# Two-layer gated graph network on one core: two half blocks of chunk 1 moved to the phase of row 2, a held block one place later, transposes in tile order

### What does this kernel compute?

```python
def _ggc(x, adj, W, wih, whh, bih, bhh):
    m = adj @ (x @ W)
    gi = m @ wih.T + bih
    gh = x @ whh.T + bhh
    i_r, i_z, i_n = jnp.split(gi, 3, axis=-1)
    h_r, h_z, h_n = jnp.split(gh, 3, axis=-1)
    r = jax.nn.sigmoid(i_r + h_r)
    z = jax.nn.sigmoid(i_z + h_z)
    n = jnp.tanh(i_n + r * h_n)
    return (1.0 - z) * n + z * x

h = jax.nn.relu(_ggc(x, adj, W1, wih1, whh1, bih1, bhh1))
x = _layernorm(x + jax.nn.relu(_ggc(h, adj, W2, wih2, whh2, bih2, bhh2)))
```

### Which lines change?

Blocks (6, 1) and (7, 1) were S blocks of four units in the phases of rows 6 and 7. Parts 0 and 1 of both are now L blocks, on the banks "rz", in the phase of row 2 (index 3 in `PHASES`), and only parts 2 and 3 stay S units. In the phase of row 3 the order `OSHO...` becomes `OSOH...`: the H block comes after one more O block. The 512 columns of a half are numbered in tile order (j, p) and no longer (p, j): the transposes of `h_keep` and the last turn read 128 columns beside one another and no longer every fourth one; the host lays `adj` and `x` out to match. The number of loads and of products stays.

```diff
--- before.py
+++ after.py
@@ -29,11 +29,12 @@
 
 
 
-PHASES = ["OOOOOOOD", "OOOLOLOLOLOLLDS", "OOHLOLOLOLODS", "OOHOSOODS", "OSHOSOODS", "OSHOSEODS", "OSHSESEOEEDS",
+PHASES = ["OOOOOOOD", "OOOLOLOLOLOLLDS", "OOHLOLOLOLODS", "OOHOSLOLODS", "OSOHSOODS", "OSHOSEODS", "OSHSESEOEEDS",
           "OSHSESESEEDS", "ESHSESESEEDSES", "EEEEEHEEEEEEEE"]
 
-AHEAD = {1: [(r, (0, 1), "rz" if r % 2 else "n") for r in range(2, 8)],
-         2: [(r, (2, 3), "shared" if r % 2 else "rz") for r in range(4, 8)]}
+AHEAD = {1: [(r, 0, (0, 1), "rz" if r % 2 else "n") for r in range(2, 8)],
+         2: [(r, 0, (2, 3), "shared" if r % 2 else "rz") for r in range(4, 8)],
+         3: [(r, 1, (0, 1), "rz") for r in range(6, 8)]}
 
 EARLY = {5: [(1, 2, "rz")],
          6: [(0, 3, "rz"), (0, 4, "rz"), (2, 3, "n"), (2, 4, "n")],
@@ -68,8 +69,9 @@
         row = phase if phase < N1 else None
         q, halves = ROWS[phase] if phase < N1 else (NB, (0, 1))
         early, ahead = iter(EARLY.get(phase, [])), iter(AHEAD.get(phase, []))
-        done = [k for p in AHEAD if p < phase for r, parts, _ in AHEAD[p] if r == q for k in parts]
-        chunk = {"O": q + 1, "S": 1 if len(done) == NQ else 0}
+        done = [(c, k) for p in AHEAD if p < phase for r, c, parts, _ in AHEAD[p] if r == q for k in parts]
+        left = iter([[k for k in range(NQ) if (c, k) not in done] for c in range(q)])
+        chunk = {"O": q + 1, "S": -1}
         for kind in order:
             def place(of, c, parts, run, pair=None, held=None):
                 for n, k in enumerate(parts):
@@ -91,8 +93,11 @@
 
                 place(0, 0, (0, 1) if row == 0 else (3,), ("O", row), held=(0, 1) if row == 0 else (2,))
             if kind == "S" and q:
-                place(q, chunk["S"], [k for k in mine if chunk["S"] or k not in done], ("S", row))
-                chunk["S"] += 1
+                parts = []
+                while not parts:
+                    parts = next(left)
+                    chunk["S"] += 1
+                place(q, chunk["S"], parts, ("S", row))
             if kind == "S" and not q:
                 place(0, 0, (2,), ("S", row))
             if kind == "H":
@@ -103,8 +108,8 @@
                 of, c, pair = next(early)
                 place(of, c, (0, 1, 2, 3), ("E", of, pair, phase), pair)
             if kind == "L":
-                of, parts, pair = next(ahead)
-                place(of, 0, parts, ("L", of, phase), pair)
+                of, c, parts, pair = next(ahead)
+                place(of, c, parts, ("L", of, phase, c), pair)
     members = {}
     for n, u in enumerate(places):
         members.setdefault(u["run"], []).append(n)
@@ -116,7 +121,7 @@
         had = tuple(h for h in range(2) if (u["q"], h) in begun or u["kind"] != "L" and (u["q"] or h))
         begun |= {(u["q"], 0), (u["q"], 1)}
         groups.append(Group(index, u["kind"], u["q"], u["pair"], members[key][0], members[key][-1],
-                            key[-1] == N1, None, had))
+                            u["kind"] != "L" and key[-1] == N1, None, had))
     for key in sorted(keys, key=lambda key: members[key][0]):
         g = keys.index(key)
         groups[g] = groups[g]._replace(before=on_pair.get(groups[g].pair))
@@ -158,7 +163,7 @@
 
 
 def looked_ahead(q):
-    return any(r == q for p in AHEAD for r, _, _ in AHEAD[p])
+    return any(r == q for p in AHEAD for r, _, _, _ in AHEAD[p])
 
 
 def h_count(chunk, tiles):
@@ -687,8 +692,8 @@
                     for at in range(0, P, 32):
                         for d in range(0, D, 32):
                             done = dve.transpose(hr[at:at + 32, row.q, tiles, d:d + 32],
-                                                 h_keep[h * D + d:h * D + d + 32, row.q, JH * at:JH * (at + 32)]
-                                                 .rearrange("f (p j) -> f j p", j=JH))
+                                                 h_keep[h * D + d:h * D + d + 32, row.q, :]
+                                                 .rearrange("f (j p) -> f j p", p=P)[:, :, at:at + 32])
                 done.then_inc(hr_ready, 1)
 
             def norm(row):
@@ -900,7 +905,7 @@
                 pe.wait_ge(new_ready, row.index + 1)
                 pe.wait_ge(z_gate_ready, gated[0])
                 pe.wait_ge(z_less_ready, gated[0])
-                source = fresh[:, :].rearrange("f (p j) -> f j p", j=JH)
+                source = fresh[:, :].rearrange("f (j p) -> f j p", p=P)
                 rows_of = z_acc[:, :].rearrange("p (h j d) -> p h j d", h=2, d=D)
                 for j in range(JH):
                     done = pe.transpose(rows_of[:, :, j, :], source[:, j, :], ident[:, :])
@@ -931,13 +936,14 @@
 
 
 
-    adj = get("adj").reshape(NB, 2, HALF, NB, 2, P, JH).transpose(0, 3, 4, 6, 5, 1, 2)
+    adj = get("adj").reshape(NB, 2, P, JH, NB, 2, P, JH).transpose(0, 4, 5, 7, 6, 1, 3, 2)
+    adj = adj.reshape(NB, NB, 2, JH, P, 2, HALF)
     adj_t = adj.reshape(NB, NB, NQ, 2, P, CH).transpose(0, 1, 2, 4, 3, 5).reshape(NB, NB, NQ, P, 2 * CH).copy()
     adj_t[0] = adj[0].transpose(0, 4, 1, 3, 2, 5).reshape(NB, NQ, P, 2 * CH)
     x = get("x")
     arrays = {"adj_t": np.ascontiguousarray(adj_t),
               "x_rows": np.ascontiguousarray(x.reshape(NB, 2, P, JH * D).transpose(0, 2, 1, 3).reshape(NB, P, KT * D)),
-              "x_pack": np.ascontiguousarray(x.reshape(NB, 2, HALF, D).transpose(0, 1, 3, 2).reshape(NB, P, HALF))}
+              "x_pack": np.ascontiguousarray(x.reshape(NB, 2, P, JH, D).transpose(0, 1, 4, 3, 2).reshape(NB, P, HALF))}
     columns = []
     for l in (1, 2):
         arrays[f"w_t{l}"] = np.ascontiguousarray(get(f"L0_gnn_W{l}").T)
```

### What did one profiled run look like?

How to read it: one execution, slowest core, us unless ns; L and a number is a source line. 1 busy time by engine, 2 the same in 40 slices (tenths; PEclk the granted TensorE clock), 3 DMA queues, 4 the chain that set the end, 5 groups by cost and what they waited for, 6 DMA issues and landing times.

```text
span 988.9 us, 10513 instructions
## 1 busy us (share of the span) xinstructions
PE 947.2 (96%) x4388; PEld 319.5 (32%) x4388; DVE 255.2 (26%) x426; ACT 74.7 (8%) x116; POOL 74.9 (8%) x86
## 2 busy tenths in 40 slices
PE   5689999999989999999999999999999999999994
PEld 1224433333323333333333333333333333333331
DVE  0022242114114103311411133012430121446366
ACT  1020020001001001000100010000110000112131
POOL 2000000000000000000000000000000000017345
PEclk9999999999999999999999999999999999999996
DMA  9999999999999999999979999999989999999980
GB/s 359 419 421 421 422 419 422 420 421 420 421 421 421 420 422 421 398 410 422 420 265 397 423 421 421 385 418 421 419 322 379 398 420 422 421 422 422 421 355 32
DMA packets 55757, 393.09 MB, mean 398 GB/s; under 512 B 6400, under 2 KB 6432, under 8 KB 8608
## 3 DMA queue, kind: packets, MB, share of 16 engines
q1 hardware_dynamic: 54288, 388.26, 95.3%
q0 software_dynamic: 1424, 4.17, 1.1%
HBM read 390.31 MB, written 2.10 MB: 397 GB/s over the span
## 4 chain that ended last, share of the span: by engine, by line
PE 80%; DMA 16%; DVE 2%; issue 1%; SPq 0%; ACT 0%; POOL 0%; POOLq 0%
PE shared_acc L855 35%; PE open_acc L855 21%; DMA ring<-adj_t 16%; PE ni_acc L855 5%; PE nh_acc L855 5%; PE r_acc L855 5%; PE z_acc L855 5%; PE ni_acc L885 2%; PE z_acc L891 2%; PE r_acc L882 1%; DVE hr L689 1%; PE z_acc L906 0%; POOL stats L792 0%; POOLq L330 0%; SPq L474 0%
## 5 line engine op out<-in xcount | busy, mean ns | idle before, releaser
L855 PE MATMUL shared_acc<-ring,hr 128*64 128x512 f32 x968 | 381.2, 593 | 0.4 <-DMA ring<-adj_t 0.4
L855 PE MATMUL shared_acc<-ring,xr 128*64 128x512 f32 x776 | 337.5, 592 | 1.4 <-DMA ring<-adj_t 1.4
L855 PE MATMUL open_acc<-ring,xr 128*64 128x512 f32 x896 | 209.2, 601 | 18.6 <-DMA ring<-adj_t 18.6
L855 PEld LDWEIGHTS shared_acc<-ring,xr 128*64 128x64 f32 x776 | 106.1, 137 | 211.9 <-issue 211.9
L855 PEld LDWEIGHTS shared_acc<-ring,hr 128*64 128x64 f32 x968 | 119.6, 137 | 35.8 <-issue 35.3
L855 PEld LDWEIGHTS open_acc<-ring,xr 128*64 128x64 f32 x896 | 68.6, 138 | 149.0 <-issue 148.7
L775 POOL TENSOR_TENSOR z_gate<-z_gate,x_keep 128x512 f32<-128x512 f32 (+1 forms) x9 | 11.4, 1268 | 820.5 <-ACT z_gate L525 820.5
L855 PE MATMUL open_acc<-held,xr 128*64 128x512 f32 x248 | 56.8, 594 | 4.9 <-DMA held<-adj_t 4.9
L518 ACT ACTIVATE r_gate<-r_acc,bias_sum 128x512 f32<-128x512 f32 (+1 forms) x17 | 11.7, 686 | 645.5 <-PE r_acc L882 645.5
L855 PE MATMUL open_acc<-ring,hr 128*64 128x512 f32 x256 | 56.9, 593 | 0.0
L689 DVE STREAM_TRANSPOSE hr<-h_keep 32x128 f32<-32x128 f32 x128 | 51.7, 404 | 7.2 <-ACT h_keep L540 5.6
(11 more groups left out here) (98 smaller groups left out, 567.4 us busy)
## 6 DMA issues: line engine op xcount, KB each, us to landing
ring<-adj_t SPq DMA_DIRECT2D x337, 1024.0 KB, 17.2
held<-adj_t SPq DMA_DIRECT2D x31, 1024.0 KB, 16.4
xr<-x_rows SPq DMA_DIRECT2D x8, 256.0 KB, 18.2
x_keep<-x_pack POOLq DMA_DIRECT2D x8, 256.0 KB, 7.2
out<-part POOLq DMA_DIRECT2D x7, 256.0 KB, 6.3
out<-part SPq DMA_DIRECT2D x1, 256.0 KB, 2.0
part<-wih_t POOLq DMA_DIRECT2D x2, 48.0 KB, 6.1
w_gate<-whh_t POOLq DMA_DIRECT2D x2, 48.0 KB, 6.4
```

The lines of the kernel that those rows point to most:

```text
L855: done = pe.matmul(pairs[pair][h][own(to), :], (hr if by_h else xr)[:, u.chunk, j, :], tile_of(u, t, h), start=(u.n, at) in sum_begins, st ...
```

### How long did it take before?

| | before |
|---|---|
| median of 3 runs | 989.88 us (988.95 to 990.21) |
| the profiled execution's own time | 990.65 us |
| its span in the trace | 988.9 us |
| TensorE busy | 947.2 us (96%) |
| DMA, mean over the span | 398 GB/s, 393.09 MB |
| VectorE busy | 255.2 us (26%) |
| chain that ended last | PE 80%, DMA 16%, DVE 2%, issue 1% |

### What happened to the run time?

Change in run time: -0.39%.

| | before | after |
|---|---|---|
| median | 990.48 us (6 runs, 988.95 to 991.16) | 985.88 us (6 runs, 984.47 to 987.82) |
| ratio, 95% interval | 1 | 0.9961 [0.9951, 0.9971] |
| span of the profiled execution | 988.9 us | 986.0 us |
| VectorE busy | 255.2 us | 247.0 us |

What follows compares the result with a forecast made beforehand. The prediction took the kernel to be bound by loads where the change acts; 3.0 us of filled idle time plus 0.5 us at the H block made 3.5 us, giving 986.3 us, with a range from 984.3 to 988.6.

Steps and rivals of the forecast that it cites:

- The main cause: Phase of row 2: four L units, each 3.43 us of work per 2.49 us load, fill 3.04 us of idle TensorE.
- the transposes lie off the path: The two new flushes and the transposes were claimed to lie off the path, with no term in the 3.5 us sum.
- a little more: An unsized extra gain on top of 3.5 us if the transposes in tile order come out quicker.
- both reach the end if later phases stay bound by TensorE: Gains of 3.0 and 0.5 us last to the end; DMA has some 9 us of stall from 500 to 550 us.
- the early gain: 3.0 us of idle TensorE filled in the phase of row 2, plus 0.5 us at the H block: 3.5 us.
- The 0.5 us for the H block of row 3: Between 310 and 323 us: H one place later gets 6.9 us more for its transposed rows, gaining 0.5 us.
- The way to the other side: Both new blocks share a bank pair; a late VectorE flush stalls TensorE some 6 us, about 993 us; slower: 0.06.

### Why the prediction came out right in time, and wrong in one step

The time was forecast at 986.3 us and is 985.88. Words used here: the phase of row q is the stretch in which row q is worked off; an S block serves both layers; an H block is the diagonal block used again for layer 2, and it needs the new rows that VectorE has transposed; a turn is the group of four transposes on TensorE at the end of a row.

**The main cause, and it was the one forecast.** In the phase of row 2 TensorE waited for data, and the two half blocks moved there bring 3.43 us of work with each load of 2.49 us. Idle TensorE between 264 and 305 us fell from 3.04 to 0.95 us, and by the last S block of row 3 the kernel was 4.7 us ahead, 0.35 of them from before the change acts. With the same blocks put into the phase of row 4, where TensorE had no idle time, and all else as in the changed kernel, the ratio to the kernel before was 1.0004 [0.9996, 1.0013] in place of 0.9961 [0.9951, 0.9971], and the idle time in the phase of row 2 was 3.69 us again: the place makes the gain.

**The step that failed: that the transposes lie off the path.** The prediction kept quicker transposes for "a little more". They decide how much of the gain reaches the end. The new phases with the old column order took 990.15 us, ratio 1.0004, no gain at all; with tile order, 985.88. By the traces the two are 2.1 us apart at the last S block; the other 2.2 us between the medians were not traced. A transpose of 32 x 128 on VectorE that reads every fourth f32 takes 403 ns (median), one that reads neighbours 303 ns, so sixteen take 5.05 us in place of 6.73. That matters because the change makes its own new wait: the half S block taken from the phase of row 7 was what covered the gates and transposes of row 6 ahead of the H block there. H waits 1.1 us with tile order and 2.7 us without. With H put one S block later the kernel without tile order went from 990.15 to 986.09 us, and the changed kernel from 985.88 to 984.27 us. So the sentence "both reach the end if later phases stay bound by TensorE" was tested only on the DMA, which had room from 500 to 550 us, as forecast (334 GB/s); but the work taken out of a late phase had been hiding a chain of VectorE.

The Trainium skill, page "Advanced Engine Details and Errata", section "SBUF Cachelines", says that SBUF has lines of 16 bytes and that an access pattern with a different line at each access is slower. The trace agrees: four f32 are 16 bytes, and the read with that stride took 403 ns against 303. No run here separates the line from the stride as such.

**The size of the early gain was put too small.** It was forecast as 3.0 + 0.5 us and measured 4.4 (4.72 less the 0.35 us that the changed kernel was ahead at 214 us). The 3.0 us of idle time were filled by only 2.1 (3.04 less 0.95); 0.5 us came from the H block of row 3 and 0.4 from the H block in the phase of row 2, which had waited for transposes too and was not in the sum. That is 3.0 us. The rest is a term that the prediction left out: starting again after a wait costs too. An S block takes 13.95 us behind a wait and 13.73 otherwise. Between 188 and 400 us ten waits became four, and if each costs as much, that is six times 0.22 us or 1.3 us, an estimate that closes the sum.

**The 0.5 us for the H block of row 3 was put down to its later place, and tile order does it too.** With the new columns alone that wait was gone as well, and in one run of the changed kernel with H put back at its old place TensorE was busy 45.00 of 45 us there. Either the tile order or the later place takes the wait away.

**Why the time came out all the same.** In the profiled executions 4.4 us were gained early where 3.5 were forecast, 1.4 us given back at the H block of row 7 (1.1 us idle and 0.2 us to start again), 1.2 us more around the data waits near 570 and 860 us, which grew from 0.3 to 0.5 and from 0.4 to 0.8 us, and some 0.6 us won in seven turns (four transposes on TensorE take 0.66 us in place of 0.75), which the prediction left out. Together that is 2.4 us, 2.7 with the 0.35 us from before the change acts, and the span is 2.9 us shorter. So the errors cancel in part, and in part the agreement is luck: the medians are 4.6 us apart, 3.9 us by the ratio, the six executions of the changed kernel lie between 984.47 and 987.82 us, and the profiled one is the slowest of them. What made the others quicker is not known; the clock at the end (below) can be a part of it, and the growth of the wait near 570 us another: with H of row 3 put back, and the same order of blocks near 570 us, TensorE was busy 50.00 of 50 us from 550 to 600 us.

**The way to the other side.** The second new block was said to risk some 6 us behind the flush of the first, for about 993 us (986.3 and 6 make 992.3, and no row gives the 6 us). It did not happen: in the phase of row 2 the changed kernel has only data waits, and none is longer than 0.5 us.

### What carries over to other kernels?

Work that is heavy on TensorE for each byte pays where TensorE waits for data. Here the same move gained 0.4% in a phase where it waited and nothing two phases later, where it was busy throughout. But before work is taken out of a late phase, ask what it hides there, and follow the chain of the other engines (gates, a flush that stands in front, transposes) to the next unit that needs their result. A cost that is off the path before the change can be on it afterwards, so two parts of a change may have to be tried together as well as alone. The fastest order tried here was the changed one with the H block of row 7 one S block later: 984.27 us.

### What did the runs show of the hardware?

A wait costs TensorE more than the idle time that the profile shows: 0.22 us in the S block behind it (13.95 against 13.73 us), and as much at the H block of row 7 (722.89 to 729.98 us, 7.09 us against the 6.87 of a block of four units with four products each). The ends of matmuls are modelled in the profile, so how the loss splits between idle time and starting again is the profile's; the sum is not.

The end of the kernel differs between executions by the clock. After the last S block TensorE idles 2.1 us and then runs the last row's gates. From the timeline of the kernel before (start us, us, engine, line, operation, idle before):

```profile
970.43 1.87 PE L882 MATMUL r_acc<-gate_in,w_gate 128*64 128x512 f32 x4 [2.14 <-issue]
972.23 1.11 PE L885 MATMUL ni_acc<-gate_in,w_gate 64*64 64x512 f32 x1
...
974.10 1.08 PE L891 MATMUL z_acc<-gate_in,w_gate 128*64 128x512 f32 x4
```

and of the new phases with the old column order:

```profile
969.78 1.08 PE L887 MATMUL r_acc<-gate_in,w_gate 128*64 128x512 f32 x4 [2.14 <-issue]
970.79 0.64 PE L890 MATMUL ni_acc<-gate_in,w_gate 64*64 64x512 f32 x1
...
971.81 1.08 PE L896 MATMUL z_acc<-gate_in,w_gate 128*64 128x512 f32 x4
```

The same gates after the same idle time take 4.75 us (970.43 to 975.18) in the one and 3.11 us in the other; the granted clock from 968.3 to 974.5 us was 0.72, so a part of that stretch went at the lower level, and 1.00, the upper one throughout. From the start of the last S units to the end it was 24.9 us in the kernel before, 24.7 us in the changed one and 23.2 us there, some 1.5 us that have nothing to do with the change. The Trainium skill, page "TensorE: Matmul & The Clock Gate", section "What's actually happening", says that an idle array is put to half its clock, 1.2 GHz in place of 2.4; the trace agrees that the clock falls after TensorE has idled at the end, and shows that it does not fall at the same moment in each execution.
